# First-layer tiles of an audio tower: two row quarters at a time, then four

## The chip, the cores and the metric

The kernel runs on one core of a Trainium2 chip. The metric is the device time of one execution in microseconds; before the change it is 2850.75 us, the median of three runs (2846.97 to 2855.18).

## The reference

The input is 64 rows of 20000 samples. Seven 1-D convolutions of 128 channels follow each other (kernel 10 stride 5, four times kernel 3 stride 2, twice kernel 2 stride 2); after each comes a layer norm over the channels and an exact Gelu. A last norm and a projection to 192 channels give 62 tokens a row. A linear attention block (no softmax) and a layer of two times four experts, with routing and a capacity, are added to them.

```python
h = x[:, None, :]
for w, g, b, s in zip(conv_ws, ln_gs, ln_bs, strides):
    h = _conv1d(h, w, s)
    h = jnp.swapaxes(h, -2, -1)
    h = _fp32_layernorm(h, g, b)
    h = jnp.swapaxes(h, -2, -1)
    h = jax.nn.gelu(h, approximate=False)
h = jnp.swapaxes(h, 1, 2)
norm_h = _fp32_layernorm(h, fln_g, fln_b)
out = norm_h @ proj_w + proj_b
...
h = h + _L0_attn_ref(_layernorm(h, axis=-1), ...)
h = h + _L0_ffn_ref(_layernorm(h, axis=-1), ...)
```

## The kernel before

The 64 rows are worked off as 32 pairs, and one round (the function `body`) takes one pair through the tower. What the engines do in a round, and in which order, is written out by hand: `order` walks over 16 convolution slots, and the tables `MID` and `END` say which other steps stand between a slot's first tap and its rest, and which come after its end. TensorE, ScalarE and VectorE each go through the same list and take their own part of each step. Words of the tables: "l" a tile of the first layer, "sum" the column sums of a group of four slots, "b" and "g" the broadcast and the Gelu of half a group, "z", "var" and "pbc" the three steps that normalise the next pair's samples, "a" one step of the attention of an older pair. Rounds 0 to 5 have no attention, and the last round has no tiles.

A slot's convolution is one matmul per tap, each in fp32, which the trace shows as two records of 500 columns. It writes one of the two banks of `ps_y`. ScalarE squares the result and copies it out; TensorE sums the squares over channels, four slots side by side in four column quarters of the array (`colsum`); VectorE turns the sums into reciprocal roots by eleven short instructions (the Newton chain, `rstd_step`); TensorE broadcasts these to all channels into the two banks of `ps_r` (`bcast`, with bf16 weights of 32 rows); VectorE multiplies (`norm`); and ScalarE applies scale, bias and Gelu (`finish`).

The first layer has 16 output phases for each pair. The samples lie in four quarters of 32 partitions each, with 20 rows in use, and a half index `h` says which eight phases a column block belongs to. The layer norm of this layer is folded into the samples: "z" multiplies them with a gram matrix into `ps_l0`, VectorE makes the product (line 701), "var" sums it, a Newton chain follows, "pbc" broadcasts into `ps_l0` again, and VectorE writes the normalised samples `xnorm` (line 704). After that a first-layer tile is a plain matmul with 20 rows: `L0_TILES` lists (h, u, g), eight tiles a pair, and each tile has two matmuls on the two neighbouring quarters 2g and 2g + 1, into the two banks of `ps_l0`. ScalarE's Gelu reads both banks at once and writes into `act0`, and the next tile waits for that Gelu. The tiles of the next pair stand after slots 8 to 15, when the slots that read `act0` (0 to 7) are done; those of the first pair come before round 0, one after another.

`ps_l0`, `ps_y` and `ps_r` have two banks each, `ps_v` (sums) and `ps_a` (attention) one: that is all of the eight banks. The sync engine loads the next pair's samples into `xin` as soon as `xnorm` of the present one is written. After the tower come routing, scatter, the experts and the gathers; they aren't touched.

Of the kernel before, what the change touches and what calls it, by code (L numbers as in the profile page):

```python
# [8 lines left out]
ACT = mybir.ActivationFunctionType  # L9
# [8 lines left out]
STRIDE0, TAPS0 = 5, 10  # L18
RES0 = 16
Q = SAMPLES // (STRIDE0 * RES0)  # L20
SPAN = STRIDE0 * RES0
HALF = RES0 // 2
PAIRS = B // 2
N = 2 * Q
BLK = N // 4
QUAD = 32
# [28 lines left out]
NS, NG = len(SLOTS), len(GROUPS)  # L55
# [1 line left out]
DEPTH = 6  # L57
MINI = [(5, 0, 2 * T5), (6, 2 * T5, 2 * T6), (7, 2 * T5 + 2 * T6, 2 * T6)]
MINI_N = 2 * T5 + 4 * T6
L0_TILES = [(h, u, g) for h in range(2) for g in range(2) for u in range(2)]  # L60
ATT = 9

MID = {0: "sum3", 4: "var sum0", 8: "sum1", 12: "sum2"}
END = {0: "a0", 1: "z b30", 2: "b31 g30", 3: "a1 g31", 4: "a2", 5: "b00 a3", 6: "b01 g00 pbc", 7: "g01",
       8: "l a4", 9: "b10 l", 10: "b11 g10 l a5", 11: "g11 l a6", 12: "l", 13: "b20 l", 14: "b21 g20 l a7", 15: "g21 l a8"}


def width(s):

    return MINI_N if SLOTS[s] == (5, 0) else N  # L70
# [7 lines left out]
def l0_index(r):  # L78

    return L0_TILES.index((r // HALF, r % 2, (r % HALF) // 4))  # L80


def order(with_old, with_next, with_att):

    out, l0 = [], 0
    for s in range(NS):
        out.append(("tap0", s))
        for words, at_end in ((MID.get(s, ""), False), (END[s], True)):
            if at_end:
                out += [("rest", s), ("square", s)]  # L90
            for word in words.split():
                if word == "l":
                    if with_next:
                        out.append(("l0", l0))
                        l0 += 1
                elif word[0] == "a":
                    if with_att:
                        out.append(("att", int(word[1])))
                elif word in ("z", "var", "pbc"):
                    if with_next:  # L100
                        out.append((word, 0))
                elif with_old or word[-2 if word[0] in "bg" else -1] != "3":
                    if word[:3] == "sum":
                        out.append(("sum", int(word[3])))
                    else:
                        out.append(({"b": "bcast", "g": "gelu"}[word[0]], (int(word[1]), int(word[2]))))
    return out


def audio_tower(nc, xt, w0, wc, aff, projw, projb, wqkv, bq, bkv, wproj, bproj, wr, br, w1, b1, w2, b2,  # L110
                ident, center, ones, onesq, gmask, rmask, vmask, amask, valid, bmask, tri, iota, ids, select, select0, partm,
                xs_dram, yc_dram, yu_dram, out):
    with ExitStack() as ctx:
        def sb(name, shape, dt=F32):
            return ctx.enter_context(nc.sbuf_tensor(name, shape, dt))

        def psum(name, shape):
            return ctx.enter_context(nc.psum_tensor(name, shape, F32))

        def sem(name):  # L120
            return ctx.enter_context(nc.semaphore(name))
# [3 lines left out]
        ps_l0 = psum("ps_l0", [P, 2, 512])  # L125
        ps_y = psum("ps_y", [P, 2, 512])
        ps_r = psum("ps_r", [P, 2, 512])
# [22 lines left out]
        aff_sb = sb("aff_sb", [P, 2, 8])  # L150
# [19 lines left out]
        act0 = pool[:, 0:at[1]].rearrange("p (r b q) -> p r b q", r=RES0, b=2)  # L170
# [8 lines left out]
        def view(name):  # L179
            a = pool[0:views[name][0], starts[name]:starts[name] + size_of[name]]  # L180
            if len(views[name]) == 3:
                a = a.rearrange("p (a n) -> p a n", a=views[name][1])
            return a
        wcv, center_sb, gmask_sb, w0c, w0t, w0r = (view(x) for x in ("wcv", "center_sb", "gmask_sb", "w0c", "w0t", "w0r"))
        projw_sb, projb_sb, wqkv_sb, bkv_sb = view("projw_sb"), view("projb_sb"), view("wqkv_sb"), view("bkv_sb")
        wproj_sb, bproj_sb, xin, xnorm = view("wproj_sb"), view("bproj_sb"), view("xin"), view("xnorm")
# [52 lines left out]
        norm_done = sem("norm_done")  # L239
# [7 lines left out]
        l0_ready = sem("l0_ready")  # L247
        l0_gelu = sem("l0_gelu")
# [259 lines left out]
        def _(act):  # L508
# [16 lines left out]
                last.then_inc(att_sb[att_set(p)], 1)  # L525

            def l0_tile(i, k):
                h, u, g = L0_TILES[k]
                r = HALF * h + 4 * g + u
                act.wait_ge(l0_ready, i * 8 + k + 1)  # L530
                nc.scalar.activation(act0[:, r:r + 3:2, :, 0:Q], ps_l0[:, :, 0:N].rearrange("p a (b q) -> p a b q", b=2),  # L531
                                     ACT.Gelu, bias=aff_sb[:, 1, 0:1], scale=aff_sb[:, 0, 0:1]).then_inc(l0_gelu, 1)

            def square(S, bank, s, half):
                act.wait_ge(y_ready, S + 1)
# [35 lines left out]
                        attention(i - DEPTH, k)  # L571

            act.wait_ge(load_w, 16 * N_WLOADS)
            for k in range(8):
                l0_tile(0, k)
            body(0, with_old=False, with_att=False)
            with act.Fori(0, DEPTH - 1) as j:
# [4 lines left out]
            for what, k in drain_order():  # L582
# [6 lines left out]
                elif what == "gelu":  # L589
                    g, pair = k  # L590
                    finish((NG * PAIRS - NG + g) * 2 + pair, g, pair, g % 2)
                elif what == "old_gelu":
                    d, pair = k
# [449 lines left out]
        def _(pe):  # L1043
            mm = nc.tensor.matmul
            pe.wait_ge(load_w, 16 * N_WLOADS)

            last = mm(ps_a[:, 0:TAPS0], center_sb, w0_sb[:], start=True, stop=True)
# [30 lines left out]
                                      parts0.bitcast(BF16)[:, 1::2], start=True, stop=True)  # L1078
                    last.then_inc(pbc_ready, 1)

            def l0_tile(i, k):
                h, u, g = L0_TILES[k]
                if k == 0:
                    pe.wait_ge(xn_ready, i + 1)
                else:
                    pe.wait_ge(l0_gelu, i * 8 + k)
                for a in range(2):
                    p0 = QUAD * (2 * g + a)
                    last = mm(ps_l0[:, a, 0:N], w0r[p0:p0 + 2 * TAPS0, u, :], xnorm[p0:p0 + 2 * TAPS0, h, :], start=True, stop=True)  # L1089
                last.then_inc(l0_ready, 1)  # L1090

            def need(i, s):

                layer, t = SLOTS[s]
                if layer == 1:
                    pe.wait_ge(l0_gelu, i * 8 + max(l0_index((2 * t + k) % RES0) for k in range(3)) + 1)
                elif layer == 2:
                    pe.wait_ge(gelu_done, i * 8 + max(((2 * t + k) % 8) // 2 for k in range(3)) + 1)
                elif not isinstance(i, int) or i:
                    pe.wait_ge(gelu_done, i * 8 - {3: 0, 4: 3, 5: 2}[layer])  # L1100
# [39 lines left out]
                                  start=(q == 0), stop=(q == 3))  # L1140
                last.then_inc(colsum_ready, 1)

            def bcast(G, n, g, pair, slots=range(4)):
                pe.wait_ge(newton, G * STEPS + STEPS)
                if not isinstance(n, int) or n:
                    pe.wait_ge(norm_done, n)
                for q in range(4):
                    for a in range(2):
                        j = 2 * pair + a
                        if j in slots:  # L1150
                            w = width(4 * g + j) // 4
                            last = mm(ps_r[:, a, q * w:(q + 1) * w], select_sb[QUAD * j:QUAD * (j + 1), q, :],  # L1152
                                      parts[QUAD * j:QUAD * (j + 1), 0:w].bitcast(BF16)[:, 1::2], start=True, stop=True)
                last.then_inc(bcast_ready, 1)
# [41 lines left out]
            def body(i, with_old=True, with_next=True, with_att=True):  # L1196
                sums0 = False
                for what, k in order(with_old, with_next, with_att):
                    if what in ("tap0", "rest"):
                        if what == "tap0":  # L1200
                            need(i, k)
                        conv(i * NS + k, k % 2, k, int(what == "rest"))
                    elif what == "sum":
                        G = (i - 1 if k == 3 else i) * NG + k
                        colsum(G, 4 * G + 4, g=k, samples_too=i + 1 if k == 1 and with_next else None)
                    elif what == "bcast":
                        g, pair = k
                        G = (i - 1 if g == 3 else i) * NG + g
                        bcast(G, 2 * G + pair, g, pair)
                    elif what == "att":  # L1210
                        attention(i - DEPTH, k)
                    elif what == "l0":
                        l0_tile(i + 1, k)
                    elif what == "var":
                        samples(i + 1, what, i * NG)
                    elif what in ("z", "pbc"):
                        samples(i + 1, what)

            for what in ("z", "var", "pbc"):
                samples(0, what)  # L1220
            for k in range(8):
                l0_tile(0, k)
            body(0, with_old=False, with_att=False)
            with pe.Fori(0, DEPTH - 1) as j:
                body(j + 1, with_att=False)
            with pe.Fori(0, PAIRS - 1 - DEPTH) as j:
                body(j + DEPTH)
            body(PAIRS - 1, with_next=False)
            for what, k in drain_order():
# [8 lines left out]
                elif what == "sum":  # L1238
                    G = NG * PAIRS - NG + k
                    colsum(G, 4 * G + 4, g=k)  # L1240
                elif what == "bcast":
                    g, pair = k
                    G = NG * PAIRS - NG + g
# [3 lines left out]
                elif what == "old_bcast":  # L1247
                    d, pair = k
# [166 lines left out]
```

## Time and profile before

| | |
|---|---|
| median of three runs | 2850.75 us (2846.97 to 2855.18) |
| the profiled execution's own time | 2848.68 us |
| its span | 2846.8 us |
| TensorE busy | 2589.0 us, 14824 matmul records |
| VectorE, ScalarE busy | 1290.6 us, 1312.8 us |
| first-layer matmuls (line 1089) | 1024 records, 284.5 us busy |
| convolution matmuls (line 1125) | 3262 records, 1434.9 us busy |
| tower | to about 2170 us of the span |

In the profile PE is TensorE's matmuls, PEld its weight loads, DVE VectorE, ACT ScalarE, SP the sync engine. Busy time of a group counts overlapping records once, and the ends of matmuls are modelled; the distance from one start to the next is the surer measure. A bracket at the end of a row is idle time before it and what ended it.

### The profile page before, as it was taken

How to read it: one execution, taken by the hardware profiler on the slowest of the kernel's cores; microseconds unless marked ns; L12 is line 12 of the kernel's file. 1: busy time of each engine (PE TensorE's matmuls, PEld its weight loads, DVE VectorE, ACT ScalarE, POOL GpSimd, SP SyncE). 2: the span in 40 equal slices, each digit the busy share in tenths (PEclk: the TensorE clock that was granted, in tenths of full speed). 3: DMA queues.
4: the chain of work that ended last, by engine and by line, in shares of the span. 5: the costliest groups of instructions: out<-in, count | busy, mean ns of one | idle time of the engine just before them, and what ended most of it. 6: DMA issues, size and time to landing. Idle time of an engine off the chain costs nothing.

```text
span 2846.8 us, 46469 instructions
## 1 busy us (share of the span) xinstructions
PE 2589.0 (91%) x14824; PEld 1368.4 (48%) x14825; DVE 1290.6 (45%) x3529; ACT 1312.8 (46%) x2015; POOL 175.4 (6%) x206
## 2 busy tenths in 40 slices
PE   3999999999999999999999999999999782899960
PEld 1444444444444444444444444444444351889960
DVE  2344444444444444444444444444444344553341
ACT  1555555555555555555555555555555310223320
POOL 2000000000000000000000000000000003022322
PEclk7999999999999999999999999999999765899985
DMA  5000000000000000000000000000000005112212
GB/s 153 5 5 5 7 7 5 5 5 5 5 5 5 5 5 5 5 5 5 5 5 5 5 5 5 5 6 6 5 0 1 1 0 168 41 60 70 74 47 67
DMA packets 59572, 58.25 MB, mean 20 GB/s; under 512 B 12136, under 2 KB 55240, under 8 KB 59408
## 3 DMA queue, kind: packets, MB, share of 16 engines
q1 hardware_dynamic: 53392, 45.19, 5.8%
q0 software_dynamic: 6144, 12.59, 1.6%
q8 instruction: 21, 0.34, 0.1%
q14 instruction: 15, 0.12, 0.0%
HBM read 36.21 MB, written 21.53 MB: 20 GB/s over the span
## 4 chain that ended last, share of the span: by engine, by line
issue 83%; PE 11%; POOL 2%; DVE 1%; SPq 1%; DMA 1%; POOLq 0%; DVEq 0%; ACT 0%
PE ps_r L1295 4%; PE ps_y L1285 2%; PE ps_l L1285 2%; PE ps_y L1286 2%; PE ps_l L1286 1%; POOL pool L502 1%; SPq L416 0%; DMA pool<-in_w 0%; PE ps_a L1259 0%; PE ps_v L1275 0%; SPq L417 0%; POOL pool L467 0%; PE ps_v L1276 0%; DMA pool<-yu_dram,src 0%; POOL trs L478 0%
## 5 line engine op out<-in xcount | busy, mean ns | idle before, releaser
L1125 PE MATMUL ps_y<-pool 128*128 128x500 f32 (+2 forms) x3262 | 1434.9, 573 | 0.0
L1125 PEld LDWEIGHTS ps_y<-pool 128*128 128x128 f32 x3262 | 567.0, 191 | 576.9 <-issue 497.5
L537 ACT ACTIVATE pool<-ps_y 128x500 f32<-128x500 f32 (+1 forms) x521 | 305.9, 587 | 998.0 <-PE ps_y L1125 998.0
L696 DVE TENSOR_TENSOR pool<-pool,ps_r 128x1000 f32<-128x1000 f32 x262 | 312.9, 1194 | 451.3 <-PE ps_r L1152 450.2
L541 ACT ACTIVATE pool<-pool,aff_sb 128x1000 f32<-128x1000 f32 (+2 forms) x330 | 333.0, 1031 | 24.0 <-DVE pool L696 24.0
L531 ACT ACTIVATE pool<-ps_l,aff_sb 128x1000 f32<-128x1000 f32 x256 | 303.3, 1185 | 25.9 <-PE ps_l L1089 25.9
L538 ACT ACTIVATE pool<-ps_y 128x500 f32<-128x500 f32 (+1 forms) x521 | 302.9, 581 | 0.0
L1089 PE MATMUL ps_l<-pool 20*128 20x500 f32 x1024 | 284.5, 632 | 13.9 <-ACT pool L531 12.6
L657 DVE TENSOR_SCALAR pool<-ps_v 128x125 f32<-128x125 f32 (+1 forms) x165 | 48.8, 311 | 353.2 <-PE ps_v L1139 352.0
L478 POOL TENSOR_TENSOR trs<-tv,mhalf 128x1 f32<-128x1 f32 x64 | 35.4, 553 | 2309.1 <-DVE tv L711 2309.1
L1152 PEld LDWEIGHTS ps_r<-pool,select_sb 32*128 32x128 bf16 x2084 | 60.5, 92 | 217.9 <-issue 184.9
L1139 PEld LDWEIGHTS ps_v<-pool,onesq_sb 128*32 128x32 f32 x4168 | 107.7, 110 | 88.4 <-issue 84.0
L1139 PE MATMUL ps_v<-pool,onesq_sb 128*32 128x125 f32 (+1 forms) x4168 | 143.0, 273 | 1.0 <-ACT pool L537 0.7
L1295 PE MATMUL ps_r<-pool 128*128 x744 | 131.4, 327 | 0.0
L1152 PE MATMUL ps_r<-pool,select_sb 32*128 32x125 bf16 (+1 forms) x2084 | 106.5, 218 | 24.0 <-DVE pool L677 20.8
L1089 PEld LDWEIGHTS ps_l<-pool 20*128 20x128 f32 x1024 | 78.8, 188 | 97.8 <-ACT pool L531 47.3
L1295 PEld LDWEIGHTS ps_r<-pool 128*128 128x128 f32 x744 | 119.5, 190 | 1.4 <-issue 1.3
L604 ACT ACTIVATE pool<-ps_l 128x512 f32<-128x512 f32 (+1 forms) x62 | 30.4, 491 | 149.6 <-PE ps_l L1286 147.4
L604 ACT ACTIVATE pool<-ps_y 128x512 f32<-128x512 f32 (+1 forms) x62 | 30.4, 491 | 132.6 <-PE ps_y L1286 132.6
L1285 PE MATMUL ps_y<-pool 128*128 128x128 f32 x372 | 75.0, 284 | 6.6 <-DVE pool L974 6.6
L1286 PE MATMUL ps_y<-pool 65*128 65x128 f32 x372 | 74.3, 282 | 0.0
L1285 PE MATMUL ps_l<-pool 128*128 128x128 f32 x372 | 73.8, 280 | 0.6 <-DVE pool L974 0.6
(245 smaller groups left out, 2352.8 us busy)
## 6 DMA issues: line engine op xcount, KB each, us to landing
pool<-in_xt SPq DMA_DIRECT2D x480, 19.5 KB
xs_dram<-zrow SPq DMA_DIRECT2D x31, 192.0 KB, 2.8
pool<-xs_dram SPq DMA_DIRECT2D x62, 96.0 KB, 1.9
pool<-in_w SPq DMA_DIRECT2D x8, 576.0 KB
yc_dram<-pool SPq DMA_DIRECT2D x34, 96.0 KB
pool<-in_w SPq DMA_DIRECT2D x8, 384.0 KB
out_dram<-h SPq DMA_DIRECT2D x8, 372.0 KB
yu_dram<-pool SPq DMA_DIRECT2D x28, 96.0 KB
```

Of the source, the lines that this page charges most:

```text
L531: nc.scalar.activation(act0[:, r:r + 3:2, :, 0:Q], ps_l0[:, :, 0:N].rearrange("p a (b q) -> p a b q", b=2), ACT.Gelu, bias=aff_sb[:, 1, 0: ...
L537: nc.scalar.activation(sq[:, s % 4, 0:n], ps_y[:, bank, 0:n], ACT.Square).then_inc(sq_done, 1)
L538: nc.scalar.activation(ycp[:, 4 * half + s % 4, 0:n], ps_y[:, bank, 0:n], ACT.Identity).then_inc(ycopy_done, 1)
L541: return nc.scalar.activation(dst, src, ACT.Identity if layer == 7 else ACT.Gelu, bias=aff_sb[:, 1, layer:layer + 1], scale=aff_sb[:, 0, l ...
L696: tt(y, y, ps_r[:, :, 0:N], ALU.mult).then_inc(norm_done, 1)
L1089: last = mm(ps_l0[:, a, 0:N], w0r[p0:p0 + 2 * TAPS0, u, :], xnorm[p0:p0 + 2 * TAPS0, h, :], start=True, stop=True)
L1125: last = mm(ps_y[:, bank, at_s:at_s + n].rearrange("p (b q) -> p b q", b=2), wcv[:, TAP0[layer] + k, :], row, start=(k == 0), stop=(k == l ...
L1139: last = mm(ps_v[QUAD * j:QUAD * (j + 1), 0:w], onesq_sb[:, q, :], sq[:, j, q * w:(q + 1) * w], start=(q == 0), stop=(q == 3))
L1152: last = mm(ps_r[:, a, q * w:(q + 1) * w], select_sb[QUAD * j:QUAD * (j + 1), q, :], parts[QUAD * j:QUAD * (j + 1), 0:w].bitcast(BF16)[:, ...
L1285: mm(at_f, w1_cur[k][:, 0, f * P:(f + 1) * P], xt_ch[k][:, 0, :], start=True, stop=False)
L1286: last = mm(at_f, w1_cur[k][0:CB + 1, 1, f * P:(f + 1) * P], xt_ch[k][0:CB + 1, 1, :], start=False, stop=True)
L1295: last = mm(out_banks[k][:, 0:C2], hid[k][:, f, :], w2_all[:, bass.ds(e * (FC * C2) + f * C2, C2)], start=(f == 0), stop=(f == FC - 1))
```

## The change

The list of tiles is ordered so that two neighbours in it have the same (h, u) and both halves g. One step "l" now makes two of them: four matmuls, one from each quarter of the rows, the first two into `ps_l0` and the other two into `ps_r`, with one signal at the end. ScalarE waits for that signal once and then does two Gelus, one on each pair of banks. There are four steps "l" a round, after slots 7, 11, 12 and 15, and four before round 0.

As `ps_r` is also the target of the broadcasts, waits are added on both sides. A tile waits for both products of the group whose broadcasts came last (`L0_AFTER`, `norm_done`), and for the Gelus of the tile before. The first broadcast of a group after a tile waits for the Gelus of the tiles so far (`l0_before`). The first broadcast of group 2 moves from the end of slot 13 into the middle of slot 14.

```diff
-L0_TILES = [(h, u, g) for h in range(2) for g in range(2) for u in range(2)]
+L0_TILES = [(h, u, g) for h in range(2) for u in range(2) for g in range(2)]
+L0_AFTER = [0, 1, 1, 2]
...
-MID = {0: "sum3", 4: "var sum0", 8: "sum1", 12: "sum2"}
-END = {0: "a0", 1: "z b30", 2: "b31 g30", 3: "a1 g31", 4: "a2", 5: "b00 a3", 6: "b01 g00 pbc", 7: "g01",
-       8: "l a4", 9: "b10 l", 10: "b11 g10 l a5", 11: "g11 l a6", 12: "l", 13: "b20 l", 14: "b21 g20 l a7", 15: "g21 l a8"}
+MID = {0: "sum3", 4: "var sum0", 8: "sum1", 12: "sum2", 14: "b20"}
+END = {0: "a0", 1: "z b30", 2: "b31 g30", 3: "a1 g31", 4: "a2", 5: "b00 a3", 6: "b01 g00 pbc", 7: "g01 l",
+       8: "a4", 9: "b10", 10: "b11 g10 a5", 11: "g11 l a6", 12: "l", 13: "", 14: "b21 g20 a7", 15: "g21 l a8"}
...
 (ScalarE)
             def l0_tile(i, k):
-                h, u, g = L0_TILES[k]
-                r = HALF * h + 4 * g + u
-                act.wait_ge(l0_ready, i * 8 + k + 1)
-                nc.scalar.activation(act0[:, r:r + 3:2, :, 0:Q], ps_l0[:, :, 0:N].rearrange("p a (b q) -> p a b q", b=2),
-                                     ACT.Gelu, bias=aff_sb[:, 1, 0:1], scale=aff_sb[:, 0, 0:1]).then_inc(l0_gelu, 1)
+                act.wait_ge(l0_ready, i * 4 + k + 1)
+                for h, u, g in L0_TILES[2 * k:2 * k + 2]:
+                    r = HALF * h + 4 * g + u
+                    banks = (ps_l0, ps_r)[g]
+                    nc.scalar.activation(act0[:, r:r + 3:2, :, 0:Q], banks[:, :, 0:N].rearrange("p a (b q) -> p a b q", b=2),
+                                         ACT.Gelu, bias=aff_sb[:, 1, 0:1], scale=aff_sb[:, 0, 0:1]).then_inc(l0_gelu, 1)
...
 (TensorE)
-            def l0_tile(i, k):
-                h, u, g = L0_TILES[k]
+            def l0_tile(i, k, norms=None):
+
+                h, u, _ = L0_TILES[2 * k]
                 if k == 0:
                     pe.wait_ge(xn_ready, i + 1)
                 else:
-                    pe.wait_ge(l0_gelu, i * 8 + k)
-                for a in range(2):
-                    p0 = QUAD * (2 * g + a)
-                    last = mm(ps_l0[:, a, 0:N], w0r[p0:p0 + 2 * TAPS0, u, :], xnorm[p0:p0 + 2 * TAPS0, h, :], start=True, stop=True)
+                    pe.wait_ge(l0_gelu, i * 8 + 2 * k)
+                if norms is not None:
+                    pe.wait_ge(norm_done, norms)
+                for g in range(4):
+                    p0 = QUAD * g
+                    last = mm((ps_l0, ps_r)[g // 2][:, g % 2, 0:N], w0r[p0:p0 + 2 * TAPS0, u, :],
+                              xnorm[p0:p0 + 2 * TAPS0, h, :], start=True, stop=True)
                 last.then_inc(l0_ready, 1)
...
-            def bcast(G, n, g, pair, slots=range(4)):
+            def bcast(G, n, g, pair, slots=range(4), l0_before=None):
                 pe.wait_ge(newton, G * STEPS + STEPS)
+                if l0_before is not None:
+                    pe.wait_ge(l0_gelu, l0_before)
...
-                        bcast(G, 2 * G + pair, g, pair)
+                        tiles = {3: i * 8 + 8, 0: None, 1: i * 8 + 10, 2: i * 8 + 14}[g]
+                        bcast(G, 2 * G + pair, g, pair, l0_before=tiles if with_next or g == 3 else None)
...
-                        l0_tile(i + 1, k)
+                        l0_tile(i + 1, k, (i * NG + L0_AFTER[k]) * 2 + 2)
...
-            for k in range(8):
+            for k in range(4):
                 l0_tile(0, k)
```

## Rows read from the trace of the kernel before

**Rows 1.** The page: busy us (share of the span) xinstructions, by engine.

```profile
PE 2589.0 (91%) x14824; PEld 1368.4 (48%) x14825; DVE 1290.6 (45%) x3529; ACT 1312.8 (46%) x2015; POOL 175.4 (6%) x206
```

**Rows 2.** Busy time by stretch: us, PE, PEld, DVE, ACT, POOL, granted clock, DMA.

```profile
600.00:1900.00 1300.00, 1296.20 (x7259) 599.22 (x7258) 623.10 (x1634) 706.86 (x1084) 21.01 (x38) 1.00 0.02 5
```

**Rows 3.** TensorE's timeline within round 14: start, length, instruction, records merged.

```profile
1019.33 0.40 PE L1152 MATMUL ps_r<-pool,select_sb 32*128 32x125 bf16 x8 [0.19 <-DVE pool L677]
1019.67 0.91 PE L1175 MATMUL ps_a<-pool 128*128 128x384 f32 x2
...
1024.86 3.52 PE L1125 MATMUL ps_y<-pool 128*128 128x500 f32 x8
1028.38 1.07 PE L1139 MATMUL ps_v<-pool,onesq_sb 128*32 128x125 f32 x32
1029.38 1.94 PE L1125 MATMUL ps_y<-pool 128*128 128x500 f32 x4
1031.25 1.11 PE L1089 MATMUL ps_l<-pool 20*128 20x500 f32 x4
1032.29 0.49 PE L1179 MATMUL ps_a<-pool 128*128 128x128 f32 x2
...
1033.64 2.78 PE L1125 MATMUL ps_y<-pool 128*128 128x500 f32 x6
1036.36 0.40 PE L1152 MATMUL ps_r<-pool,select_sb 32*128 32x125 bf16 x8
1036.60 1.06 PE L1089 MATMUL ps_l<-pool 20*128 20x500 f32 x4
1037.59 2.79 PE L1125 MATMUL ps_y<-pool 128*128 128x500 f32 x6
...
1042.77 1.81 PE L1125 MATMUL ps_y<-pool 128*128 128x248 f32 x10
```

**Rows 4.** The same timeline, cut to 1031.2 to 1031.6: what starts by then.

```profile
1031.25 0.69 PE L1089 MATMUL ps_l<-pool 20*128 20x500 f32 x2
```

**Rows 5.** The same timeline, cut to 1028.3 to 1028.45.

```profile
1028.38 0.32 PE L1139 MATMUL ps_v<-pool,onesq_sb 128*32 128x125 f32 x4
```

**Rows 6.** VectorE's timeline in the same round.

```profile
1025.71 1.19 DVE L704 TENSOR_TENSOR pool<-ps_l,pool 128x1000 f32<-128x1000 f32 x1
...
1036.90 1.20 DVE L696 TENSOR_TENSOR pool<-pool,ps_r 128x1000 f32<-128x1000 f32 x1 [2.53 <-PE ps_r L1152]
```

**Rows 7.** ScalarE's timeline in the same round, after slot 11.

```profile
1044.62 0.58 ACT L537 ACTIVATE pool<-ps_y 128x496 f32<-128x496 f32 x1 [0.65 <-PE ps_y L1125]
...
1045.56 1.22 ACT L541 ACTIVATE pool<-pool,aff_sb 128x1000 f32<-128x1000 f32 x1
1046.67 1.19 ACT L531 ACTIVATE pool<-ps_l,aff_sb 128x1000 f32<-128x1000 f32 x1
```

**Rows 8.** TensorE's timeline before round 0: eight tiles, then the first convolution.

```profile
43.52 2.04 PE L1089 MATMUL ps_l<-pool 20*128 20x500 f32 x4 [1.29 <-DVE pool L704]
48.19 2.04 PE L1089 MATMUL ps_l<-pool 20*128 20x500 f32 x4 [2.63 <-ACT pool L531]
...
68.12 2.04 PE L1089 MATMUL ps_l<-pool 20*128 20x500 f32 x4 [1.29 <-ACT pool L531]
70.09 5.40 PE L1125 MATMUL ps_y<-pool 128*128 128x500 f32 x7
```

**Rows 9.** ScalarE's timeline before round 0.

```profile
45.65 1.28 ACT L531 ACT_TABLE_LOAD   x1 [45.65 <-PE ps_l L1089]
46.95 1.19 ACT L531 ACTIVATE pool<-ps_l,aff_sb 128x1000 f32<-128x1000 f32 x1
```

**Rows 10.** TensorE's waits from 75 to 470 us: us in total, times, longest.

```profile
PE ps_r L1152 <- DVE pool L677: 10.5, 6, 1.8
PE ps_l L1089 <- ACT pool L531: 2.2, 6, 0.4
```

**Rows 11.** Busy time by stretch before round 0, columns as in rows 2.

```profile
55.00:60.00 5.00, 3.71 (x8) 0.83 (x8) 0.00 (x0) 1.18 (x1) 0.00 (x0) 0.50 0.00 0
```

More of the change, by code:

```diff
@@ L1220, in _ @@
                 samples(0, what)
-            for k in range(8):
+            for k in range(4):
                 l0_tile(0, k)
```

## The prediction

> **What bounds the kernel now.** The first page gives TensorE 91% of the span, against 46% for ScalarE and 45% for VectorE [rows 1]; it says which engine to look at, not where. The busy time by stretch is read second: from 600 to 1900 us, which is 19 rounds of the tower, TensorE is busy 1296.20 of 1300 us at a granted clock of 1.00 (the 2.4 GHz level), with VectorE and ScalarE at about half [rows 2]. In that stage nothing but what TensorE executes sets the time, so I count TensorE's rows one by one, from each start to the next start (a row's own length overlaps its successor).
>
> In its timeline [rows 3] the convolution runs as groups of records, two records per fp32 matmul: eight take 3.52 (1024.86 to 1028.38), six 2.72 (1033.64 to 1036.36), four 1.87 (1029.38 to 1031.25). So a record is about 0.42 us and every interruption adds some 0.2. A first-layer tile that interrupts alone takes 1.04 (1031.25 to 1032.29): two times 0.42 plus 0.2, though it has four records. A shorter window, 1031.2 to 1031.6 [rows 4], shows why: in it only two of the four begin, merged at 1031.25 and 0.69 long together, hardly more than one alone; they are the first passes of the two quarters, side by side, and the second passes follow side by side. A tile that follows a broadcast costs 0.24 + 0.99 = 1.23 with it (1036.36, 1036.60, 1037.59), where a broadcast by itself costs 0.34 (1019.33 to 1019.67).
>
> **The change, part by part.** Eight two-quarter tiles a round become four four-quarter tiles, and ScalarE's eight Gelus stay eight. The open price is that of a four-quarter tile: the trace before has never more than two row quarters at work. Bounds: 1.04, if all four first passes start together as two do now; 1.87, if the second two quarters follow the first two (0.83 more); 3.53, if all four go in single file (four times 0.83, and 0.2). The nearest rows are the two-quarter tile itself and the column sums, where four matmuls on four column quarters begin before 1028.45, merged at 1028.38 [rows 5]. Both say that neighbours in the array don't wait for each other, so I take 1.04.
>
> The Trainium skill's page "TensorE: Matmul & The Clock Gate", section "Part 3: Packing small matmuls — row/col tiling", speaks against taking four for one: it gives 3.07x as the measured speed-up of four row tiles of 32 rows at 512 columns. By that a tile's passes would stretch by 4/3.07 = 1.30 and the sum would end at 2762 instead of 2731, an estimate. The two-quarter rows show no stretch (0.83 of streaming, as a full-array matmul has), and no row shows four.
>
> A round with attention, piece by piece, at 1.04 [rows 3]:
> - After slot 7 a new tile splits the group of eight: 3.52 becomes 2.72 + 1.04 + 1.03 (two records, by 1.87 less 0.84) = 4.79. Plus 1.27.
> - After slot 8 the tile beside attention goes: minus 1.04.
> - After slots 9 and 10 broadcast and tile (1.23) become a broadcast alone (0.34): minus 0.89 each, 1.78.
> - Slots 11, 12 and 15 keep a tile each, now of four quarters: 0.
> - The two broadcasts of group 2: before, six records, broadcast and tile, six records, broadcast and tile: 2.72 + 1.23 + 2.72 + 1.23 = 7.90. After, the first one stands between the two parts of slot 14: eight records, broadcast, four records, broadcast: 3.52 + 0.34 + 1.87 + 0.34 = 6.07. Minus 1.83.
>
> Sum: 1.27 - 1.04 - 1.78 - 1.83 = minus 3.38 us a round. The interruptions stay eight, so nearly all of it is four times 0.83 of streaming.
>
> Rounds 6 to 30 (25 of them) have attention: 25 x 3.38 = 84.5. Rounds 0 to 5 have none; there the tile after slot 8 lies between convolutions (1.87 + 1.04 + 2.72 becomes ten records, 4.36), so the round gives 3.61, and the wait of 0.37 for a Gelu that each shows (2.2 in 6 times [rows 10]) goes with its place: 6 x 3.98 = 23.9. Their larger wait, up to 1.8 for VectorE's Newton chain [rows 10], stays, since the sum that feeds it and the broadcast after it don't move.
>
> Before round 0 the eight tiles have nothing beside them [rows 8, 9]: at the clock of 0.50 (1.2 GHz) each takes 2.04 and waits for its Gelu, period (68.12 - 48.19)/6 = 3.32, and the convolution starts at 70.09. After: the first tile and the table load as before, first Gelu at 46.95, the second 1.11 later (the pitch of two back to back, 1045.56 to 1046.67 [rows 7]), its end at 49.25. TensorE goes on 0.05 later, as it does now. Each further tile is 2.04, 0.04 to ScalarE, 1.11 + 1.19 and 0.05: 4.43. Tiles start at 49.30, 53.73 and 58.16, the convolution 1.97 later at 60.13: minus 10.0. The next pair of samples is needed 10 us sooner by the first round's gram product, but between 55 and 60 us the DMA engines already move nothing [rows 11], so it has landed before the convolution starts.
>
> Total 84.5 + 23.9 + 10.0 = 118. Round 31 and the rest have no tile and only start earlier.
>
> **The new waits, and what stands behind each.** TensorE runs its list in order: a wait stalls the convolution queued behind it, and no one can cover that. So each needs its slack, from rows:
> - Tile 0 needs the normalised samples: VectorE's product ends at 1025.71 + 1.19 = 1026.90, TensorE arrives at 1024.86 + 2.72 = 1027.58 [rows 3, 6]. Slack 0.68. Before, the slot in between covered this.
> - Borrowed banks: a broadcast's product ends 1.74 after the broadcast starts (1036.36 to 1036.90 + 1.20) [rows 3, 6]. Tile 1 comes after a broadcast (0.34) and slot 11 (the ten short records at 1042.77, 1.81 less the overlap of 0.07 that the rows of six have between length and pitch): 2.08, slack 0.34 without attention and more with it. The second broadcast of group 2 follows the first by 0.34 + 1.87 = 2.21: slack 0.47. Tile 3 follows the last by more.
> - Tiles 1 and 2 are one slot apart, the closest two. ScalarE, from the end of slot 11: square and copy 0.94, the waiting Gelu 1.11, tile 1's two 1.11 + 1.19: 4.35 [rows 7]. TensorE until tile 2: 1.04 + 1.03 + 1.00 for the column sums (1028.38 to 1029.38) + 1.87 = 4.94 without attention. Slack 0.59; the broadcast after tile 2 has a whole slot more.
>
> Squares wait behind the doubled Gelus, but a convolution bank is taken again two slots later, over 5 us, so I cost that at nothing; without that cover it would be up to 1.1 us a tile.
>
> **Rivals.**
> - *Four quarters stretch each other.* By a share x of the 0.83, each of 124 tiles costs 0.83x more: 103x us. For: no row with four quarters, and eight pass results instead of four to be written. Against: two show no stretch. With x between 0 (the forecast) and 1 (the next case but one), and nearer to 0 by the rows of two, I price it at 0.3: 31 us given back, 2762. (The Trainium skill's 3.07x, above, would be this case.)
> - *A doubled Gelu or a borrowed bank is late.* The smallest slacks are 0.34 and 0.47. If one wait of up to 1.1, a Gelu's length, opened in every round, 31 x 1.1 = 34 us come back: 2765. For: ScalarE's work comes in lumps of 2.3. Against: every slack above.
> - *The change does not do what it says:* the third and fourth quarter begin only when the first two have ended. The tile is 1.87, 124 x 0.83 = 103 us and 7 at the half clock before round 0 come back: 2841, on the edge of no change.
> - *Slower: single file.* A tile of 3.53 costs 2.49 more, 124 times, 309, and some 20 before round 0: 3060. It decides from 1.04 + 118/124 = 1.99 us a tile upwards, just over the pairwise case. Against: quarters already overlap in pairs.
>
> **How the numbers follow.** The sum is made against the profiled execution, 2848.68 us with a span of 2846.8, which lies 2.1 below the median shown: 2848.7 - 118 = 2730.7, forecast 2731. Chances: forecast 0.77, stretch 0.09, a late Gelu or bank 0.07, pairs 0.03, single file or some other loss 0.04. The likeliest case alone spans 2722 to 2740: 4 us either way from the three runs shown (2846.97 to 2855.18), 2.5 us below for what I left out where attention now follows convolution directly (half of an interruption's 0.2, in 25 rounds), and some 5 above for slacks that a few rounds use up. The range takes in the stretch and the late Gelu, 2719 to 2770. About 0.3%, 8.5 us, is what a measurement can tell from no change: faster 0.93, same 0.03, slower 0.04.
>
> **What would show it.** Right: the same 1024 records in 128 groups of eight, the first four of each begun together, 1.04 to the next row (2.04 before round 0); rounds of about 65.05 us instead of 68.43; no wait of TensorE for a Gelu or a product once attention runs; convolution from 60 us. Wrong: a tile over 1.2 us (stretch), second passes of two quarters before first passes of the others (pairs), or idle time of TensorE that ends with a Gelu or a product.

## The result, and the profile after

The changed kernel takes 2722.97 us (median of four runs, 2721.34 to 2725.21), against 2849.47 for the kernel before, four runs too. The ratio is 0.9555, 95% interval 0.9541 to 0.9568. The forecast was 2731. The profiled execution took 2722.51 us with a span of 2720.7; the span before was 2846.8, so 126.1 us went, where the sum had 118.

The page: busy time, share and instructions by engine. It answers to [rows 1].

```profile
PE 2467.2 (91%) x14824; PEld 1336.1 (49%) x14825; DVE 1287.4 (47%) x3529; ACT 1301.9 (48%) x2015; POOL 175.1 (6%) x206
```

Not one instruction less on any engine, and the same 91%. What fell is busy time: TensorE's by 121.8 us, because overlapping records count once, its weight loads' by 32.3 and ScalarE's by 10.9. The share tells nothing of the gain.

Busy time by stretch, columns as in [rows 2]:

```profile
600.00:1900.00 1300.00, 1296.23 (x7656) 612.09 (x7654) 654.04 (x1722) 740.49 (x1146) 22.03 (x40) 1.00 0.02 5
```

TensorE is as full as before (1296.23 of 1300 us at the upper clock level), but 7656 of its matmuls fit in where 7259 did: 5.5% more.

TensorE's timeline in a round with attention, answering to [rows 3]. The gram product that opens a round, then the stretch from the second broadcast of group 0 to attention after slot 8, then the next round's gram product (its row is cut short by the end of the view):

```profile
999.98 1.84 PE L1064 MATMUL ps_l<-pool,gram 128*128 128x500 f32 x4
...
1021.84 0.41 PE L1160 MATMUL ps_r<-pool,select_sb 32*128 32x125 bf16 x8
1022.18 0.62 PE L1079 MATMUL ps_l<-pool,select_sb 128*128 128x250 bf16 x4
1022.64 2.68 PE L1131 MATMUL ps_y<-pool 128*128 128x500 f32 x6
1025.24 0.69 PE L1094 MATMUL ps_l<-pool 20*128 20x500 f32 x2
1025.26 0.69 PE L1094 MATMUL ps_r<-pool 20*128 20x500 f32 x2
1025.77 0.58 PE L1094 MATMUL ps_l<-pool 20*128 20x500 f32 x2
1025.78 0.58 PE L1094 MATMUL ps_r<-pool 20*128 20x500 f32 x2
1026.30 1.10 PE L1131 MATMUL ps_y<-pool 128*128 128x500 f32 x2
1027.33 1.07 PE L1145 MATMUL ps_v<-pool,onesq_sb 128*32 128x125 f32 x32
1028.33 1.94 PE L1131 MATMUL ps_y<-pool 128*128 128x500 f32 x4
1030.11 0.38 PE L1187 MATMUL ps_a<-pool 128*128 128x128 f32 x2
1030.42 0.33 PE L1188 MATMUL ps_a<-pool 128*64 128x64 f32 x2
...
1064.82 1.42 PE L1064 MATMUL ps_l<-pool,gram 128*128 128x500 f32 x3
```

One tile is the four rows at line 1094: two records into `ps_l0` and two into `ps_r` begin within 0.02 us (the first passes of the four quarters), and 0.52 later the four second passes. From 1025.24 to the convolution at 1026.30 it takes 1.06 (1.05 unrounded), where two quarters took 1.04. The gram product stands at 999.98 and 1064.82: a round of 64.84 us. In the kernel before it was 68.42, from these rows (the last one cut as above; the mean of 24 rounds is 68.43):

```profile
999.69 2.68 PE L1125 MATMUL ps_y<-pool 128*128 128x500 f32 x6
1002.21 1.84 PE L1062 MATMUL ps_l<-pool,gram 128*128 128x500 f32 x4
...
1070.63 1.42 PE L1062 MATMUL ps_l<-pool,gram 128*128 128x500 f32 x3
```

TensorE's waits, from 460 to 1900 us:

```profile
PE ps_r L1160 <- DVE pool L679: 4.1, 22, 0.2
```

That is the Newton chain, 0.2 a round, as before. No tile and no broadcast waits for a Gelu or a product in 22 rounds. From 75 to 460 us, where the kernel before had six waits for a Gelu [rows 10], only the Newton chain is waited for as well (10.7 us in 7 times).

Before round 0, answering to [rows 8]:

```profile
42.95 1.20 PE L1094 MATMUL ps_l<-pool 20*128 20x500 f32 x2 [1.29 <-DVE pool L706]
...
48.73 1.20 PE L1094 MATMUL ps_l<-pool 20*128 20x500 f32 x2 [3.73 <-ACT pool L533]
...
53.16 1.20 PE L1094 MATMUL ps_l<-pool 20*128 20x500 f32 x2 [2.38 <-ACT pool L533]
...
57.59 1.20 PE L1094 MATMUL ps_l<-pool 20*128 20x500 f32 x2 [2.38 <-ACT pool L533]
...
59.56 7.19 PE L1131 MATMUL ps_y<-pool 128*128 128x500 f32 x12
```

The tiles from the second on are 4.43 apart, as worked out, and the convolution starts at 59.56.

### The profile page after: what moved, and what is told of

Its sections match the earlier page's. It is cut to its first block, busy times and chain, and to the rows that moved or that the text cites. A ratio compares the mean times of both kernels' runs of the same rounds, so it can differ in the third digit from the quotient of the medians.

```text
span 2720.7 us, 46473 instructions
## 1 busy us (share of the span) xinstructions
PE 2467.2 (91%) x14824; PEld 1336.1 (49%) x14825; DVE 1287.4 (47%) x3529; ACT 1301.9 (48%) x2015; POOL 175.1 (6%) x206
## 4 chain that ended last, share of the span: by engine, by line
issue 82%; PE 11%; POOL 2%; DVE 1%; SPq 1%; DMA 1%; POOLq 0%; DVEq 0%; ACT 0%
PE ps_r L1304 4%; PE ps_l L1294 2%; PE ps_l L1295 2%; PE ps_y L1294 2%; PE ps_y L1295 1%; POOL pool L503 1%; SPq L417 0%; DMA pool<-in_w 0%; PE ps_a L1268 0%; PE ps_v L1284 0%; SPq L418 0%; POOL pool L468 0%; PE ps_v L1285 0%; POOL trs L479 0%; DMA pool<-yu_dram,src 0%
## 5 line engine op out<-in xcount | busy, mean ns | idle before, releaser
L533 ACT ACTIVATE pool<-ps_l,aff_sb 128x1000 f32<-128x1000 f32 x128 | 151.4, 1183 | 7.1 <-PE ps_r L1094 6.5
L1094 PE MATMUL ps_l<-pool 20*128 20x500 f32 x512 | 145.4, 645 | 9.8 <-ACT pool L533 8.5
L533 ACT ACTIVATE pool<-ps_r,aff_sb 128x1000 f32<-128x1000 f32 x128 | 151.7, 1185 | 0.0
L1094 PE MATMUL ps_r<-pool 20*128 20x500 f32 x512 | 145.4, 645 | 0.0
L1094 PEld LDWEIGHTS ps_l<-pool 20*128 20x128 f32 x512 | 39.1, 186 | 87.2 <-issue 63.5
L1294 PE MATMUL ps_y<-pool 128*128 128x128 f32 x372 | 74.8, 283 | 6.6 <-DVE pool L976 6.6
```

Source lines behind the costliest of these rows:

```text
L533: nc.scalar.activation(act0[:, r:r + 3:2, :, 0:Q], banks[:, :, 0:N].rearrange("p a (b q) -> p a b q", b=2), ACT.Gelu, bias=aff_sb[:, 1, 0: ...
L1094: last = mm((ps_l0, ps_r)[g // 2][:, g % 2, 0:N], w0r[p0:p0 + 2 * TAPS0, u, :], xnorm[p0:p0 + 2 * TAPS0, h, :], start=True, stop=True)
L1294: mm(at_f, w1_cur[k][:, 0, f * P:(f + 1) * P], xt_ch[k][:, 0, :], start=True, stop=False)
```

## The experiments

The theory under test: the time went because four quarters stream in the stretch of two, and nothing was lost because each new wait lies behind a slot of convolution. All changes below are to the changed kernel unless said otherwise.

**Two quarters used twice.** The steps, banks, signals and Gelus stay; only the overlap of quarters 2 and 3 with 0 and 1 goes.

```diff
-                    p0 = QUAD * g
+                    p0 = QUAD * (g % 2)
```

> The third and fourth matmul of each tile read quarters 0 and 1 again instead of 2 and 3 (half of the first layer's phases get the wrong samples); steps, signals, banks, waits and Gelus are those of the changed kernel. Theory (the gain is four quarters streaming at once): two matmuls share a quarter, so a tile is 1.05 + 0.83 = 1.88 us, a round with attention 64.83 + 3.34 = 68.17, before round 0 a tile 3.6 to 3.7 instead of 1.97; 124 x 0.83 + 4 x 1.67 = 110 more than the changed kernel: about 2833. Rival (the gain is fewer steps and signals, one long stop instead of two): no change, about 2723.

2832.33 us (2828.69 to 2834.13), ratio to the kernel before 0.9937 (0.9922 to 0.9952). One tile in TensorE's timeline:

```profile
1013.64 1.11 PE L1094 MATMUL ps_l<-pool 20*128 20x500 f32 x4
1014.59 1.00 PE L1094 MATMUL ps_r<-pool 20*128 20x500 f32 x4
1015.52 1.11 PE L1131 MATMUL ps_y<-pool 128*128 128x500 f32 x2
```

1.88 from the first to the convolution, as the theory has it, and a round with attention takes 68.14, where 68.17 were expected. 109 of the 126 us are back. The other 16, against the 2848.43 of the kernel before in these runs, are gained without the overlap: by longer steps, fewer stops and fewer waits (0.29 a round with attention, for one), which no run separates. Some 3 us of it in the profiled executions are the clock, which stood at 0.50 for 3.4 us three times in the rounds of the kernel before and once in those of this run. The rival falls as the account of the main gain.

**One quarter four times.**

```diff
-                    p0 = QUAD * g
+                    p0 = 0
```

> All four matmuls of a tile read quarter 0 (three quarters of the phases get the wrong samples), the rest is the changed kernel. Theory (a tile costs 0.83 for each matmul that shares its quarter, and 0.2): 3.53 us a tile, a round 64.83 + 4 x 2.5 = 74.8, 124 x 2.5 + 4 x 5 = 330 more: about 3053, slower than before the change. Rival (the array overlaps neighbouring matmuls in any place): a tile under 3 us, under 2990.

3240.62 us (one run): the theory's direction, but 188 us too much. The tile is as expected, 3.55 in TensorE's timeline:

```profile
1005.54 1.94 PE L1094 MATMUL ps_l<-pool 20*128 20x500 f32 x4
1007.32 1.83 PE L1094 MATMUL ps_r<-pool 20*128 20x500 f32 x4
1009.09 0.39 PE L1200 MATMUL ps_a<-wr_sb,pool 128*128 128x8 f32 x2
```

The busy time by stretch shows the rest:

```profile
600.00:1900.00 1300.00, 1296.95 (x6167) 604.81 (x6168) 525.36 (x1381) 603.34 (x924) 17.69 (x32) 0.92 0.02 4
1000.00:1009.40 9.40, 9.40 (x39) 4.06 (x38) 2.56 (x3) 6.09 (x12) 0.00 (x0) 1.00 0.00 0
1009.40:1016.20 6.80, 6.80 (x40) 3.56 (x40) 2.27 (x9) 2.06 (x2) 0.00 (x0) 0.50 0.00 0
1016.20:1040.00 23.80, 23.61 (x119) 10.92 (x118) 14.48 (x40) 9.50 (x17) 0.55 (x1) 1.00 0.00 0
```

TensorE is busy without a gap, yet right after the tile the clock stands at 0.50 (1.2 GHz) for 6.8 us, and at 0.92 in the mean of the stage. That is nearly all of the miss: over 24 rounds with attention the mean round is 80.78, of which 12.8 stand at 0.50; half of them is lost, and 80.78 less 6.4 is 74.4, where 74.8 were expected. My theory had no place for the clock, so the next run takes the rows at work as the suspect.

**One file, but all 128 rows.** The same columns and Gelus; each matmul contracts the whole height.

```diff
-                    last = mm((ps_l0, ps_r)[g // 2][:, g % 2, 0:N], w0r[p0:p0 + 2 * TAPS0, u, :],
-                              xnorm[p0:p0 + 2 * TAPS0, h, :], start=True, stop=True)
+                    last = mm((ps_l0, ps_r)[g // 2][:, g % 2, 0:N], w0r[:, u, :],
+                              xnorm[:, h, :], start=True, stop=True)
```

> As the kernel with all four matmuls of a tile on one quarter, but each now contracts all 128 rows (the samples of all quarters are mixed, so the first layer is wrong); the same number of columns, steps, waits and Gelus. Theory (the clock fell there because only 20 of 128 rows were at work for 3.5 us): the tile is again 3.53 us, but the clock stays at its upper level in the rounds, about 3050. Rival (the clock falls for the length of the tile, its lack of new weights or the Gelus behind it, whatever the rows): falls as often as before, about 3240.

3005.80 us (one run), 235 less than with 20 rows.

```profile
600.00:1900.00 1300.00, 1296.54 (x6782) 630.90 (x6782) 580.00 (x1532) 661.36 (x1014) 19.84 (x36) 1.00 0.02 4
```

The clock is at 1.00 again with TensorE just as busy. The edit changes only which rows the tiles' matmuls use. But that also makes the tile 0.2 shorter and takes away the step between a part of the array and the whole of it on either side, and the tiles of the kernel with two quarters used twice have such steps at a mean clock of 1.00. So the rows are the likely cause; the two runs, one execution each, don't show what about them it is. (The run came out 44 under the estimate: the tile takes 3.35 in TensorE's timeline, 1025.53 to 1028.88, and not 3.55, and the convolution beside it is some 0.09 shorter on either side, so a round takes 73.27.)

**The broadcast put back to the end of slot 13.**

```diff
-MID = {..., 12: "sum2", 14: "b20"}
+MID = {..., 12: "sum2"}
-       ..., 13: "", ...
+       ..., 13: "b20", ...
```

> The first broadcast of group 2 goes back from the middle of slot 14 to the end of slot 13, where it was before the change. Theory (every wait has slack; the place only decides how the convolution is cut): 2.72 + 0.33 + 2.72 instead of 3.56 + 0.33 + 1.88, the same 5.77; a round stays at 64.83, the time within 0.1% of 2723. Its wait for the Gelus of tile 2 has a slack of about 0.4 us there. Rival (the move was needed, the borrowed bank comes late): idle time of TensorE at that broadcast that ends with a Gelu, up to 1.1 us a round, up to 2757.

2722.52 us (2719.37 to 2724.94, five runs) beside 2722.97: the same, its rounds as long to 0.02 us, and its only wait is the Newton chain again (4.2 us in 22 times). This move gave nothing and cost nothing.

**A borrowed bank without its cover.**

```diff
-       ..., 10: "b11 g10 a5", 11: "g11 l a6", ...
+       ..., 10: "b11 l g10 a5", 11: "g11 a6", ...
```

> The changed kernel with tile 1 moved from the end of slot 11 to the end of slot 10, straight behind the second broadcast of group 1, whose banks it needs. Theory (a borrowed bank costs nothing only because a slot of convolution lies between): TensorE waits 1.74 + 0.05 - 0.24 = about 1.5 us there in each of 31 rounds, and saves 0.1 to 0.3 in stops: 37 to 45 us more than the changed kernel, about 2764. Rival (the wait is hidden by work already issued): no change, 2723.

2827.63 us (2825.55 to 2829.31), 105 more than the changed kernel where about 41 were expected. The waits from 460 to 1900 us, then two lines of the timeline, then two stretches of the same round:

```profile
PE ps_l L1094 <- DVE pool L698: 28.9, 21, 1.4
PE ps_a L1197 <- ACT pool L523: 5.8, 7, 0.8
PE ps_r L1160 <- DVE pool L679: 4.0, 21, 0.2
```

```profile
1017.87 0.41 PE L1160 MATMUL ps_r<-pool,select_sb 32*128 32x125 bf16 x8
1019.65 0.69 PE L1094 MATMUL ps_l<-pool 20*128 20x500 f32 x2 [1.38 <-DVE pool L698]
```

```profile
600.00:1900.00 1300.00, 1265.24 (x7261) 605.11 (x7260) 620.71 (x1636) 702.87 (x1084) 20.95 (x38) 0.97 0.02 5
1020.90:1031.10 10.20, 10.20 (x56) 6.66 (x55) 1.69 (x7) 5.79 (x8) 0.55 (x1) 0.50 0.00 0
```

The wait is nearly the one that was worked out, 1.38 a round for the product (about 1.5 expected); 31 of them are 43 us. Two prices were missing. After the stop the clock falls to 0.50 in 14 of 21 rounds, here for 10.2 us, in which half the work is lost; the mean of the stage is 0.97. In the other seven, where the clock stays up, TensorE is sooner at the attention step that follows and waits another 0.8 there, since ScalarE copies attention's result out only after the doubled Gelu ahead of it. So both kinds of rounds pay: 67.2 without a fall, up to 70.7 with the longest, 68.27 in the mean, where the changed kernel has 64.83.

**Steps moved to stops that are there anyway.**

```diff
-MID = {0: "sum3", 4: "var sum0", 8: "sum1", 12: "sum2", 14: "b20"}
+MID = {0: "sum3 a0", 4: "var sum0 a2", 8: "l sum1 a4", 12: "sum2", 14: "b20"}
-END = {0: "a0", ..., 2: "b31 g30", 3: "a1 g31", 4: "a2", ..., 7: "g01 l", 8: "a4", ...
+END = {0: "", ..., 2: "b31 a1 g30", 3: "g31", 4: "", ..., 7: "g01", 8: "", ...
```

> Four attention steps and tile 0 move to places where the convolution is interrupted anyway: a0 behind the sums of group 3, a1 behind a broadcast, a2 and a4 behind sums, tile 0 ahead of the sums of group 1. Theory (an interruption costs TensorE about 0.1 us on either side, where the next convolution's weights and the end of the last are not covered): 0.1 for each attention step in 25 rounds and 0.17 for tile 0 in 31, 15 us less than the changed kernel: about 2708. Rival (a moved step meets a wait on ScalarE or VectorE that its old place covered): 2723 or more, with idle time of TensorE at one of the moved steps.

2714.42 us (2713.22 to 2716.62), ratio 0.9527 (0.9514 to 0.954) to the kernel before: faster than the changed one by 8.5 us, about half of what I expected. Its rounds with attention are 0.23 shorter, not 0.57. No step waits, so the rival falls as well; the price of a stop was wrong. In TensorE's timeline a0 now stands behind the sums:

```profile
1055.56 1.07 PE L1145 MATMUL ps_v<-pool,onesq_sb 128*32 128x125 f32 x32
1056.56 0.59 PE L1173 MATMUL ps_a<-pool,nout 128*128 128x192 f32 x2
1056.99 4.36 PE L1131 MATMUL ps_y<-pool 128*128 128x500 f32 x10
```

Here a0 takes 0.43 to the next start; behind a convolution, before the move, it took 0.33 (1061.97 to 1062.30 in the changed kernel). This attention step and the convolution both use the full array, and one behind the other costs nearly nothing; it is the step between matmuls of the full array and those of a part of it that costs about 0.1 on either side. Six records of convolution show it: 2.52 between two steps on the full array (999.69 to 1002.21 in the kernel before, above), 2.60 with a part of it on one side (1022.64 to 1025.24 in the changed kernel, above), 2.72 with a part on both [rows 3]. Tile 0, which now shares its stop with the sums, gave most of the 0.23: in the rounds without attention, where it alone moves, a round is 0.21 shorter.

**Broadcasts of four quarters too** (on top of the last one). Both halves of groups 0, 1 and 2 go in one step, into `ps_r` and `ps_l0`, and VectorE's second product reads `ps_l0`. The tables, VectorE's part and a wait of "pbc" for that product are left out here.

```diff
...
+            def bcast4(G, g, l0_before=None):
+                pe.wait_ge(newton, G * STEPS + STEPS)
+                if l0_before is not None:
+                    pe.wait_ge(l0_gelu, l0_before)
+                if not isinstance(G, int) or G:
+                    pe.wait_ge(norm_done, 2 * G)
+                for q in range(4):
+                    for j in range(4):
+                        w = width(4 * g + j) // 4
+                        last = mm((ps_r, ps_l0)[j // 2][:, j % 2, q * w:(q + 1) * w], select_sb[QUAD * j:QUAD * (j + 1), q, :],
+                                  parts[QUAD * j:QUAD * (j + 1), 0:w].bitcast(BF16)[:, 1::2], start=True, stop=True)
+                        if q == 3 and j % 2:
+                            last.then_inc(bcast_ready, 1)
...
```

> On top of the merged kernel the broadcasts of groups 0, 1 and 2 also take four row quarters at once: both halves of a group in one step, into the two banks of ps_r and the two of ps_l0, which is free there; group 3 stays in halves. Theory (four quarters at once cost what two do, and each change between convolution and a step of another kind costs about 0.1): of six broadcasts a round three go, each with 0.33 and its stops, some 0.5: 1.5 to 1.6 us in 32 rounds, 50 us less than the merged kernel: about 2665. Rival (the price was the passes of long fp32 matmuls only; eight short matmuls of each half, 0.05 apart, don't overlap in fours): a four-quarter broadcast of 0.55, a gain of 0.3 each, 28 us: about 2686. Other rival (a product is late in the two halves' common step): idle time at the tile after it.

2672.43 us (2669.89 to 2675.28), ratio 0.9384 (0.9371 to 0.9397) to the kernel before: the fastest version, 42 us under the merged one where 50 were expected. A round with attention takes 63.11, 1.49 less. Some 5 of the missing 8 us are the clock: in the profiled execution it fell three times in rounds 0 to 5, and not once there in the merged kernel's. The first and last rows of one such broadcast, and what follows it:

```profile
1011.98 0.23 PE L1181 MATMUL ps_r<-pool,select_sb 32*128 32x125 bf16 x2
1011.99 0.23 PE L1181 MATMUL ps_l<-pool,select_sb 32*128 32x125 bf16 x2
...
1012.17 0.21 PE L1181 MATMUL ps_l<-pool,select_sb 32*128 32x125 bf16 x2
1012.31 2.79 PE L1139 MATMUL ps_y<-pool 128*128 128x500 f32 x6
```

0.33 for sixteen matmuls, what eight took [rows 3]: short bf16 matmuls overlap in fours as well, so the rival of 0.55 falls. No wait but the Newton chain's.

## Why the prediction was right, and where its sizes were off

**The tile.** Taken at 1.04, measured 1.05. The first two experiments make a ladder of it: 1.05, 1.88 and 3.55 us with one, two and four matmuls to a quarter, 0.83 for each. The rival in which quarters stretch each other is out. Of the two rivals that these experiments play through, pairs were priced at 2841 (2832 measured) and single file at 3060, 181 too low, since the price had no place for the clock. The 3.07x of the Trainium skill's page "TensorE: Matmul & The Clock Gate", section "Part 3: Packing small matmuls — row/col tiling", is below what these traces show within a busy stream: 3.55 to 1.05 is 3.4x, with the 0.2 of stops in both, and without them, 3.35 to 0.85, it is 3.9x.

**The waits.** Each slack held: no wait opened, and where I took one cover away, the wait came at 1.38, near the 1.40 that my sum leaves (1.74 less the broadcast's 0.34). But my rival of a late bank was priced too low, at no more than the wait itself (34 us): 31 waits of 1.38 are 43, and with the clock and the queue on ScalarE the run cost 105.

**A round with attention.** Predicted 3.38 less, measured 3.60 (24 rounds, 86.4). Two terms were too dear. The six records after slot 7 take 2.60, not 2.72, because the full-array broadcast ahead of them is no step between a part of the array and the whole of it (1022.64 to 1025.24). After slot 8, where I took away the tile's 1.04 alone and kept the rest for the range, four records take 1.78 instead of 1.87 and the first attention pair 0.31 instead of 0.42. That is 0.3; the tiles' extra 0.01 each and a group of eight records that takes 3.56 instead of 3.52 (1047.48 to 1051.04) take 0.08 of it back.

**Rounds without attention and the clock.** Predicted 3.98, measured 4.03 where the clock had no part. In three of the six the gain was about 1.7 larger: there the kernel before had its clock fall, each time right after the wait of about 1.75 for the Newton chain. One such wait in TensorE's timeline and the stretch that follows it, from the kernel before:

```profile
281.46 0.40 PE L1152 MATMUL ps_r<-pool,select_sb 32*128 32x125 bf16 x8 [1.75 <-DVE pool L677]
```

```profile
282.80:286.10 3.30, 3.30 (x5) 0.91 (x3) 0.39 (x1) 0.00 (x0) 0.00 (x0) 0.50 0.00 0
```

The changed kernel has the same six waits but one such fall, in round 0. Three against one is 3.4 us, and that part is luck: my sum has no term for it, and with the same six waits of 1.74 to 1.75 the traces show no fall in the merged kernel, three with the broadcasts of four quarters and six with the full-height tiles. Why a given wait is followed by a fall and another is not wasn't tried.

**The sum.** To the first round's gram product 10.8 us were gained (10.0 predicted; 0.6 of it in loads and sums before the first tile, which the change doesn't touch), in the next six rounds 27.4, in 24 rounds 86.4, and 1.5 from the last gram product on (round 30's tiles, less some 2 us that came back in the later stages): 126.1. The forecast lay 8 us above: 5 by the rounds with attention, 3 by the clock.

## What to carry to other kernels

Matmuls on few rows are worth collecting until all four row quarters are at work: on a TensorE that is hardly ever idle the time fell mainly by the streaming that now overlaps (109 of 126 us), and it took borrowed banks to do it. Lend a bank only where a stretch of other work covers the time until it is read, and price a wait on the bounding engine above its own length, since the clock may fall after it. Ask where else the same overlap is left: the broadcasts gave another 42 us.

## What the runs showed of the hardware that was not expected

- TensorE's clock fell while TensorE was busy all the time: at 20 of 128 rows in single file the mean clock was 0.92 from 600 to 1900 us, and 1.00 with the same columns at 128 rows, or with two quarters at a time in tiles of 1.88 us (there one stretch of 3.4 us at 0.50 in that time).
- A stop of 1.38 us a round was enough for the mean clock to drop to 0.97, with stretches of up to 10.2 us at 0.50.
- Full-array matmuls of another shape between convolutions cost almost nothing beyond themselves; a step between the full array and a part of it costs about 0.1 us each way (2.52, 2.60 and 2.72 us for six records of convolution).
